# Image-resampling convolution on TensorE: upsampling matmuls issued ahead of the bank-sharing fills

## The diff under test

In each step of the convolution, the code that issues columns_up (even steps) and rows_up (odd steps of a pair's second image) is moved ahead of the group-norm sums and the fill. It was behind them. The waits move with it; no instruction is added or removed.

```diff
--- before.py
+++ after.py
@@ -543,6 +543,22 @@
                         narrow(base + i - 1, i - 1, first)
                     elif not first:
                         narrow(base - 1, NB - 1, False)
+                    if i % 2 == 0 and (i + 2 < NB or b == 0 or more):
+
+                        pe.wait_ge(up_free, base + i + 2)
+                        pe.wait_ge(a_free, NA * p + NA + (min(NA, i // 2) if b and more else 0))
+                        if i + 2 < NB:
+                            columns_up(b, par, i // 2 + 1)
+                        else:
+                            columns_up(1 - b, par, 0)
+                    if i % 2 and b and more and i // 2 < NA:
+                        if i == 1:
+                            pe.wait_ge(xc_ready, XPARTS * p + 2 * XPARTS)
+
+                        pe.wait_ge(up_free, base + i + 3)
+
+                        pe.sem_inc(begun, 1)
+                        rows_up(i // 2, px)
                     if b and more and i in GN_AT:
                         if i == GN_AT[0]:
                             bank_free(n + last[1], last[0], last[2])
@@ -561,22 +577,6 @@
                         else:
                             rows_down(n + ago, x)
                         last = fill
-                    if i % 2 == 0 and (i + 2 < NB or b == 0 or more):
-
-                        pe.wait_ge(up_free, base + i + 2)
-                        pe.wait_ge(a_free, NA * p + NA + (min(NA, i // 2) if b and more else 0))
-                        if i + 2 < NB:
-                            columns_up(b, par, i // 2 + 1)
-                        else:
-                            columns_up(1 - b, par, 0)
-                    if i % 2 and b and more and i // 2 < NA:
-                        if i == 1:
-                            pe.wait_ge(xc_ready, XPARTS * p + 2 * XPARTS)
-
-                        pe.wait_ge(up_free, base + i + 3)
-
-                        pe.sem_inc(begun, 1)
-                        rows_up(i // 2, px)
 
             row_sums(0)
             for fill in range(NA):
```

## The program it belongs to

```python
# x: (16, 64, 64, 96) float32
def _L0_conv_ref(x, W1, b1, W2, b2, coef):
    xc = jnp.transpose(x, (0, 3, 1, 2))
    xu = _upsample_rfft(xc)                 # 64x64 -> 128x128, band-limited
    h = jnp.transpose(xu, (0, 2, 3, 1))
    h = h @ W1.T + b1                       # 96 -> 384
    h = coef[:, 0] + coef[:, 1] * h + coef[:, 2] * (h * h)
    h = h @ W2.T + b2                       # 384 -> 96
    hc = jnp.transpose(h, (0, 3, 1, 2))
    hl = _lpf_rfft(hc, cutoff=0.5)
    out = hl[:, :, ::2, ::2]
    return jnp.transpose(out, (0, 2, 3, 1))
...
x = x + _L0_conv_ref(_gn(x), L0_conv_W1, L0_conv_b1, L0_conv_W2, L0_conv_b2, L0_conv_coef)
```

## Where the time went without the edit

| | |
|---|---|
| median of 3 runs | 3433.98 us (3433.66 to 3437.72) |
| the profiled execution | 3437.72 us, span 3435.9 us |
| PE busy | 3132.6 us (91% of the span) |
| PEld busy | 2547.7 us (74%) |
| DVE / ACT / POOL busy | 2240.0 / 1979.4 / 1213.7 us |
| mean granted TensorE clock | 0.973 of full speed |

### Its profile

One profiled execution on the slowest core, in us unless ns is written; L12 is line 12 of the kernel. 1 busy time (PEld: TensorE's weight loads), 2 busy tenths in 40 slices (PEclk: granted clock), 3 DMA queues, 4 the chain that ended last, 5 costly groups with the idle time before them and its releaser, 6 DMA issues. The chain is left out here.

```text
span 3435.9 us, 103793 instructions
## 1 busy us (share of the span) xinstructions
PE 3132.6 (91%) x38968; PEld 2547.7 (74%) x38968; DVE 2240.0 (65%) x5367; ACT 1979.4 (58%) x3233; POOL 1213.7 (35%) x1274
## 2 busy tenths in 40 slices
PE   6999999999999999999999599996999998677776
PEld 5888888888888878888888377775888888333333
DVE  3645546546556456465455398885767676799998
ACT  3555555545555545555555155553666666688887
POOL 4524424324334244243333155552000000355555
PEclk9999999999999999999999699998999999899999
DMA  2434554355255344543553645545756562977652
GB/s 84 70 62 96 75 85 102 54 89 107 50 106 88 67 87 75 84 101 54 82 84 68 163 177 201 198 168 145 173 139 154 135 156 73 233 160 166 148 126 60
DMA packets 341900, 390.51 MB, mean 114 GB/s; under 512 B 190390, under 2 KB 298138, under 8 KB 341146
## 3 DMA queue, kind: packets, MB, share of 16 engines
q1 hardware_dynamic: 341402, 383.79, 50.1%
HBM read 220.12 MB, written 163.58 MB: 112 GB/s over the span
## 5 line engine op out<-in xcount | busy, mean ns | idle before, releaser
L730 DVE TENSOR_TENSOR c_s<-c_lin,c_ph 128x384 f32<-128x384 f32 x1152 | 638.4, 554 | 722.8 <-ACT c_lin L631 716.9
L631 ACT ACTIVATE c_lin<-c_ph,c_coef 128x384 f32<-128x384 f32 x1152 | 719.1, 669 | 476.0 <-PE c_ph L486 463.4
L500 PE MATMUL c_pv<-c_w,c_s 128*64 128x96 f32 x13824 | 659.1, 250 | 0.0
L500 PEld LDWEIGHTS c_pv<-c_w,c_s 128*64 128x64 f32 x13824 | 586.9, 137 | 96.4 <-issue 96.4
L397 POOL CAST c_x_hi<-c_xn 96x384 fp32r<-96x384 f32 x384 | 192.7, 502 | 1106.0 <-ACT c_xn L623 1103.6
L623 ACT ACTIVATE c_xn<-c_px,c_shift,c_rstd 96x384 f32<-96x384 f32 x384 | 254.0, 662 | 394.2 <-PE c_px L469 392.5
L481 PE MATMUL c_ph<-c_x_hi,c_w_hi 97*128 97x384 f32 x1152 | 430.8, 374 | 9.4 <-issue 8.0
L399 POOL TENSOR_TENSOR c_x_lo<-c_xn,c_x_hi 96x384 fp32r<-96x384 f32 x384 | 385.1, 1003 | 30.8
L486 PE MATMUL c_ph<-c_x_lo,c_w_hi 97*128 97x384 f32 x1152 | 392.1, 340 | 1.2 <-issue 1.1
L482 PE MATMUL c_ph<-c_x_hi,c_w_lo 97*128 97x384 f32 x1152 | 389.6, 338 | 0.0
L481 PEld LDWEIGHTS c_ph<-c_x_hi,c_w_hi 97*128 97x128 f32 x1152 | 217.0, 188 | 76.3 <-issue 35.4
(11 more groups left out here) (134 smaller groups left out, 5496.2 us busy)
## 6 DMA issues: line engine op xcount, KB each, us to landing
rows<-r_seg SPq DMA_DIRECT2D x64, 768.0 KB, 3.2
zt<-c_u SPq DMA_DIRECT2D x384, 96.0 KB, 2.5
c_z<-zt SPq DMA_DIRECT2D x96, 384.0 KB, 7.0
m_a<-rows SPq DMA_DIRECT2D x96, 288.0 KB, 5.1
c_xl<-in_x SPq DMA_DIRECT2D x32, 768.0 KB, 5.1
c_res<-in_x SPq DMA_DIRECT2D x96, 256.0 KB, 4.2
t<-c_res SPq DMA_DIRECT2D x96, 256.0 KB, 3.2
r_t<-t SPq DMA_DIRECT2D x32, 768.0 KB, 7.8
```

What stands on the lines that cost most here:

```text
L500: last = nc.tensor.matmul(pv[SIDE * half:SIDE * (half + 1), i % 2, C * j:C * (j + 1)], s[:, i % 2, m, at:at + SIDE], w2[:, m, :], start=(m ...
L631: nc.scalar.activation(lin[:, m, :], ph[:, m, 0:BN], ACT.Identity, bias=coef[:, m, 1:2], scale=coef[:, m, 2:3]).then_inc(lin_ready, 1)
L730: nc.vector.tensor_tensor(s[:, i % 2, m, :], lin[:, m, :], ph[:, m, 0:BN], ALU.mult).then_inc(h_free, 1)
```

## Expected

TensorE was taken to bound the convolution stage, about 1,900 us. 181 x 0.10 = 18 us of seams, less 1 or 2 us, gave 3434 + 16 = 3450 us; the forecast was 3449 us, range 3433 to 3457 us.

## On the chip

The edit cost 0.68% of the run time.

The changed kernel takes 3457.39 us (median of six runs, 3453.09 to 3459.94) where the kernel before takes 3433.82 us: ratio 1.0068, interval 1.0055 to 1.0081, so it is slower by about 23.6 us. The prediction had the direction and the kind of cause, but said 3449 us with an upper bound of 3457.

What follows compares the result with a forecast made beforehand.

Steps and rivals of the forecast that it cites:

- an earlier upsampling would gain next to nothing: Convolution stage: TensorE sets the time, so starting the consumers of px some 0.9 us sooner buys nothing at the end.
- The 1 or 2 us: Whole kernel: what the earlier upsampling output may return, set against the 18 us loss.
- a hidden weight load per step: Narrow to fill: its hidden load becomes exposed in 181 steps where upsampling meets a fill, costing 18 us.
- the price of the seam: After narrow: 1.64 us start to start before upsampling against 1.54 before a fill, so 0.10 us per step.
- the shape of the tiles: Seams after narrow: the fill shares narrow's 64-column tiles and hides its load; the upsampling's tiles differ, so loads are exposed.
- The strongest other way: Fill behind upsampling: load hides, seams trade places, few us of idle vanish; 3431 us, no slower (within 0.2%: 0.25).

## Looking back

### Why the prediction was right in kind and wrong in size

The changed kernel is slower because in 181 steps the fill no longer stands right behind narrow, where its first weight load ran hidden under narrow's last matmuls. With the upsampling between them that load is exposed, and each such step takes 0.15 us longer. (A step runs the groups widen, L481 to L486, and narrow, L500; the fill is columns_down, L513, or rows_down, L524; the upsampling is columns_up, L469, or rows_up, L459. A seam is the place where one group follows another.)

**That an earlier upsampling would gain next to nothing: right.** The step was that TensorE bounds the convolution and every other engine has slack. From 200 to 1000 us TensorE is busy for 793.03 us before and 792.21 us after. ScalarE only waits elsewhere: its idle time ahead of the upsampled rows falls from 394 to 273 us and that ahead of widen's results rises from 476 to 618 us. With the upsampling put even further ahead, in front of narrow, in 69 steps, the kernel took 3434.69 us, ratio 1.0003 to the kernel before (0.9994 to 1.0013). The 1 or 2 us that the prediction took off for an earlier upsampling do not show as less waiting: from 100 to 1900 us TensorE idles for 14.4 us before and 14.2 after.

**That the loss would be a hidden weight load per step: right, and the main cause.** With 69 such steps changed alone the kernel took 3442.86 us, 10.3 us more, 0.15 us a step; 181 steps at the 0.15 us that the traces show are 27.2 us. They shrink towards the measured 23.6 us since some steps became shorter. In 14 steps the group-norm sums now stand ahead of widen, whose first weight load (97x128) starts 0.03 us ahead of its matmul there, behind their weights (128x128 and 128x96). The prediction had not priced these steps, and they give back 1.6 us. In 110 more steps (75 with columns_down alone, 35 with rows_up and columns_down) widen reads 0.024 us less, 2.6 us in all; why was not tried. Steps added up by kind give 27.2 - 1.6 - 2.6 = 22.9 us (rounded at the end), and the traces 22.7 us from the first widen to the last.

**The step that failed: the price of the seam.** The sum was 181 x 0.10 = 18 us, less 1 or 2 us, and the forecast 3449 us. The 0.10 us were the difference between 1.64 and 1.54 us from the start of narrow to the start of the next group, and the true price is 0.15 us. The prediction left the fill's own length unchanged, and the difference of the starts is only the part that lies ahead of the next matmul's recorded start. When the fill's load is hidden, the fill's first matmul is recorded 0.08 us after the load; when it is exposed, both start together in the records, and the rest of the load falls into the length of the fill. So columns_down grew from 1.075 to 1.126 us and rows_down from 0.960 to 1.009 us, and the seam costs 0.100 + 0.051 (or 0.049) = 0.15 us. 3433.8 + 22.9 us is 3457 us, where 3457.39 us was measured. A warning stood in the trace before: the fill's load started at 818.42, 0.08 us ahead of its matmul, which itself starts 1.54 us after narrow. From load to load that is 1.46 us in the hidden case against 1.64 in the exposed one, a difference of 0.18 us. With it the estimate would have had 0.10 and 0.18 as bounds (18 to 33 us) and its middle near the truth.

**What gets hidden, and what does not.** The prediction laid the exposure to the shape of the tiles. The test was to give narrow 128-column tiles and leave all orders and waits. Then the fill's load behind narrow was exposed in the order of before too (columns_down 1.126 us), narrow's own load hid under widen (widen 1.668 us instead of 1.783), and the medians of the steps became equal in the two orders, 5.720 and 5.720 us. The total of the two orders differed by 3.6 us instead of 23.6 (3589.2 and 3592.76 us). A cause in the waits in front of the groups, or in constant against computed weights, would have left the fill's load hidden. Engines thrown out of step are not excluded by this test alone, since the wide narrow makes each step some 0.2 to 0.5 us longer and so gives them more slack; but with the narrow tiles TensorE idles no longer in the changed order (14.2 us from 100 to 1900 us against 14.4), and the loss stands in the seams. The Trainium skill, page TensorEngine Tiling (Array Packing), section Key Properties, says "Changing tiling mode (not just tile) drains the TensorE". The trace agrees as far as it shows it: a first load behind such a change starts no more than 0.01 us ahead of its matmul anywhere in the convolution, and one more change costs 0.15 us. If the mode goes by the rows and columns of the weights, narrow (128 rows, 64 columns) to fill (128 or 96 rows, 64 columns) is one mode, and the upsampling (64 rows) another; the trace agrees there too, as the 96-row rows_down hid its load like the 128-row columns_down, both 1.536 us behind narrow's start.

**The strongest other way** that the prediction named was that the fill's load would hide under the upsampling's last matmul, and the seams would only trade places. It did not: the fill behind the upsampling read 1.126 and 1.009 us in all four kinds of step.

### What to carry to other kernels

Where TensorE is full, the order of small groups can be a cost by itself, as it was here: put groups whose weights have the same tile shape next to each other, and count for each order how often the shape changes. Price a seam over a whole period of the loop. The distance of two recorded matmul starts gave 0.10 us here and that of two load starts 0.18 us, and the truth was 0.15, since an exposed load also lengthens the group behind it. And an earlier start for a consumer is worth only what its wait costs the engine that sets the end, here nothing.

### What the runs showed of the hardware

A change of tile shape between two groups of fp32 matmuls cost 0.15 us against none, at a granted clock of 0.99 to 1.00 (the 2.4 GHz level). Constant weights (the fill's) and computed weights (narrow's) were each seen hidden and exposed. Rows alone suffice for a change: rows_up (64x64 weights) behind narrow (128x64) is exposed at 1.636 us. So do columns alone: the fill (128x64) behind the wide narrow (128x128) is exposed at 1.126 us. 96 or 97 rows against 128 did not count as one: rows_down (96x64) starts its load 0.08 us ahead behind narrow (128x64), and the wide narrow (128x128) 0.17 us ahead behind widen (97x128). Splitting a 128-column product in two halves of 64 columns was the cheaper form here: from start to start 36 instructions took 1.54 to 1.64 us, 18 wide ones 1.93 to 2.07 us, and the wide kernel was slower by 157 us, though it hid narrow's own first load under widen.
